# Sorted-edge slots split by phase, and the node table made in three parts, in a one-core GNN and mixture-of-experts kernel

### What is the reference?

```python
x = x + gnn(layernorm(x), rbf=edge_attr_64, factor=edge_weight1, sph0=edge_attr3_5x1, sph1=edge_attr3_3x1, j=dst, i=src)
x = x + moe(layernorm(x))

def gnn(x, ...):
    _x = x @ W_down + b_down                       # 256 -> 64: the node table
    l0_pair = _x[j] * rbf_r * factor_r             # gathered by dst
    agg0 = segment_sum(l0_pair, i, N)              # summed by src
    agg1 = segment_sum(l0_pair[:, None, :] * sph_v1, i, N)
    aggh = segment_sum(l0_pair[:, None, :] * sph_v0, i, N)
    l0 = _x * agg0 @ W_up0 + b_up0
    l1 = sum(square(_x[:, None, :] * agg1 @ W_up1), axis=1)
    lh = sum(square(_x[:, None, :] * aggh @ W_uph), axis=1)
    h = silu(layernorm(concat([l0, l1, lh]) @ W_n1 + b_n1) * ln_g + ln_b)
    return h @ W_n2 + b_n2 + x
```

### What was edited?

- `sorted_edges` becomes two regions. Edges of the first 8 chunks go to 196 buckets of 128 slots, the other edges to 196 buckets of 256 slots; TensorE's running count starts anew at chunk 8. The first region is cleared by one transfer on ScalarE's queue, issued when the first 8 of 25 node tiles are loaded. The second is cleared by 8 transfers of an eighth each on SyncE's queue, one after the loads of each of the chunks 0 to 7, and GpSimd waits for all of them ahead of chunk 8.
- The table is made and stored in three parts of 8, 8 and 9 node tiles. The first part precedes chunk 0; parts 1 and 2 come, on TensorE, VectorE and ScalarE, after the work of chunks 0 and 1. The first two windows need part 0 alone, the next two part 1, all others all parts.
- The input loads on SyncE's queue stand in another order, and each pair of buckets is read back by two transfers, one from each region, instead of one.

The diff, cut (names of semaphores and two lines that clamp the first windows to their part are left out):

```diff
--- before
+++ after
...
-ROWS = NB * CAP
+
+FIRST = 8
+CAP1, CAP2 = L, 2 * L
+ROWS1 = NB * CAP1
+ROWS = ROWS1 + NB * CAP2
+PIECE = NB * CAP2 // FIRST
...
-ZREPS = 84
+ZCOLS = 7 * REC
 WORK = 10632
 BW = PLANES * W
-XGRP = 5
 XBATCH = -(-NT // STEP)
 
 DEPTH = 8
+
+TPARTS = ((0, STEP), (STEP, 2 * STEP), (2 * STEP, NT))
+XPARTS = ((0, STEP // 2), (STEP // 2, STEP), (STEP, 2 * STEP), (2 * STEP, NT - 1))
...
-            for g in range(XGRP):
-                t0, t1 = g * XGRP, min((g + 1) * XGRP, NT - 1)
+            def load_x(g):
+                t0, t1 = XPARTS[g]
                 sp.dma_start(res[:, t0:t1, :], x[t0 * L:t1 * L, :].rearrange("(t p) d -> p t d", p=L)).then_inc(ld_x[g], 16)
-            sp.wait_ge(s["msets"], 1)
-            sp.dma_start(res[0:N_TAIL, NT - 1, :], x[N_FULL:N, :]).then_inc(ld_x[XGRP], 16)
-            sp.dma_start(facs, fac).then_inc(s["ld_edge"], 16)
-            sp.dma_start(sph3, sph_a).then_inc(s["ld_edge"], 16)
-            sp.dma_start(sph5, sph_b).then_inc(s["ld_edge"], 16)
+
+            load_x(0)
+            load_x(1)
...
+            def clear(c):
+                rows = srt[ROWS1 + c * PIECE:ROWS1 + (c + 1) * PIECE, :]
+                sp.dma_start(rows.rearrange("(p a) r -> p (a r)", p=L).rearrange("p (n c) -> p n c", c=ZCOLS),
+                             zeros.unsqueeze(1).broadcast_to([L, PIECE * REC // L // ZCOLS, ZCOLS])).then_inc(s["zfill2"], 16)
+
+            load_near(0, 0)
+            load_near(0, 1)
+            sp.dma_start(facs, fac).then_inc(s["ld_edge"], 16)
+            sp.dma_start(sph3, sph_a).then_inc(s["ld_edge"], 16)
+            sp.dma_start(sph5, sph_b).then_inc(s["ld_edge"], 16)
+            load_rows(0, 0)
+            load_x(2)
+            load_near(0, 2)
+            load_near(0, 3)
+            load_rows(0, 1)
+            load_x(3)
+            sp.wait_ge(s["msets"], 1)
+            sp.dma_start(res[0:N_TAIL, NT - 1, :], x[N_FULL:N, :]).then_inc(ld_x[len(XPARTS)], 16)
+            sp.wait_ge(s["base_set"], 1)
             for par in range(2):
-                load_rows(0, par)
-                load_near(0, 2 * par)
-                load_near(0, 2 * par + 1)
-            sp.wait_ge(s["base_set"], 1)
-            sp.wait_ge(s["tbl3_out"], 16)
-            for n in range(4):
-                load_window(0, n)
-            with sp.Fori(1, CHUNKS // 2) as i:
+                sp.wait_ge(tbl3[par], 16)
+                load_window(0, 2 * par)
+                load_window(0, 2 * par + 1)
+                sp.wait_ge(s["zeros_set"], 1)
+                clear(par)
+            sp.wait_ge(tbl3[2], 16)
+
+            def load_chunk(i, par):
+                load_near(i, 2 * par)
+                load_near(i, 2 * par + 1)
+                load_window(i, 2 * par)
+                load_window(i, 2 * par + 1)
+                load_rows(i, par)
+
+            for c in range(2, FIRST):
+                load_chunk(c // 2, c % 2)
+                clear(c)
+            with sp.Fori(FIRST // 2, CHUNKS // 2) as i:
                 for par in range(2):
-                    load_near(i, 2 * par)
-                    load_near(i, 2 * par + 1)
-                    load_window(i, 2 * par)
-                    load_window(i, 2 * par + 1)
-                    load_rows(i, par)
+                    load_chunk(i, par)
 
             for par in range(2):
                 sp.wait_ge(scat[par], CHUNK * 16 * (CHUNKS // 2))
-            by_pair = srt.rearrange("(b m p s) r -> b p m s r", b=PAIRS, m=2, s=SLOTS)
+            first = srt[0:ROWS1, :].rearrange("(b m p) r -> b p m r", b=PAIRS, m=2)
+            others = srt[ROWS1:ROWS, :].rearrange("(b m p s) r -> b p m (s r)", b=PAIRS, m=2, s=SLOTS - 1)
 
             def load_bucket(i, j):
                 b = i * RING + j
                 if not (isinstance(i, int) and i == 0):
                     sp.wait_ge(s["agg_ps"], b + 1)
-                sp.dma_start(ring[j], by_pair[bass.ds(b, 1), :, :, :, :].rearrange("b p m s r -> (b p) m s r")).then_inc(ld_ring[j], 16)
+                sp.dma_start(ring[j][:, :, 0, :], first[bass.ds(b, 1), :, :, :].rearrange("b p m r -> (b p) m r")).then_inc(ld_ring[j], 16)
+                sp.dma_start(ring[j][:, :, 1:, :].rearrange("p m s r -> p m (s r)"),
+                             others[bass.ds(b, 1), :, :, :].rearrange("b p m r -> (b p) m r")).then_inc(ld_ring[j], 16)
...
-            with gp.Fori(0, CHUNKS // 2) as i:
+            with gp.Fori(0, FIRST // 2) as i:
+                scatter_chunk(i, 0)
+                scatter_chunk(i, 1)
+            gp.wait_ge(s["zfill2"], 16 * FIRST)
+            with gp.Fori(FIRST // 2, CHUNKS // 2) as i:
...
-            for g in range(XGRP + 1):
-                act.wait_ge(ld_x[g], 16)
-            act.dma_start(srt.rearrange("(p a) r -> p (a r)", p=L).rearrange("p (n c) -> p n c", c=zcols),
-                          zeros.unsqueeze(1).broadcast_to([L, ZREPS, zcols])).then_inc(s["zfill"], 16)
+            act.wait_ge(ld_x[0], 16)
+            act.wait_ge(ld_x[1], 16)
+            act.dma_start(srt[0:ROWS1, :].rearrange("(p a) r -> p (a r)", p=L).rearrange("p (n c) -> p n c", c=ZCOLS),
+                          zeros.unsqueeze(1).broadcast_to([L, ROWS1 * REC // L // ZCOLS, ZCOLS])).then_inc(s["zfill"], 16)
 
             for n_, k in (("agg_sb", 1), ("up_sb", 2), ("sil_out", 2), ("th_sb", 1), ("tx_sb", 2), ("g4_sb", 1),
                           ("h_sb", 2), ("mt_sb", 2), ("mh_sb", 2)):
                 act.sem_inc(s[n_], k)
 
-            for t in range(NT):
+            def turned(t):
                 act.wait_ge(s["xn_read"], t + 1)
                 act.activation(xnt[:, t, :, :], ps[1 + t % 2][:, 0:D].rearrange("p (k n) -> p k n", k=2), ACT.Copy).then_inc(s["xt_sb"], 1)
 
-            act.wait_ge(s["tab_sb"], XBATCH)
-            act.dma_start(table3.rearrange("(t p) c -> p t c", p=L), tab3.rearrange("p t j c -> p t (j c)")).then_inc(s["tbl3_out"], 16)
-            act.dma_start(table.rearrange("(t p) c -> p t c", p=L), tab).then_inc(s["tbl_out"], 16)
+            def store_part(g):
+                t0, t1 = TPARTS[g]
+                act.wait_ge(s["tab_sb"], -(-t1 // STEP))
+                act.dma_start(table3[t0 * L:t1 * L, :].rearrange("(t p) c -> p t c", p=L),
+                              tab3[:, t0:t1, :, :].rearrange("p t j c -> p t (j c)")).then_inc(tbl3[g], 16)
...
-            for par in range(2):
-                picks(0, 2 * par)
-                picks(0, 2 * par + 1)
-                fields(0, par)
+            for g in range(len(TPARTS)):
+                if g < 2:
+                    picks(0, 2 * g)
+                    picks(0, 2 * g + 1)
+                    fields(0, g)
+                for t in range(*TPARTS[g]):
+                    turned(t)
+                store_part(g)
+            act.dma_start(table.rearrange("(t p) c -> p t c", p=L), tab).then_inc(s["tbl_out"], 16)
...
-            turn_x0(0)
+            def table_part(g):
+                t0, t1 = TPARTS[g]
+                turn_x0(t0)
+                for t in range(t0, t1):
+                    if t + 1 < t1:
+                        turn_x0(t + 1)
+                    proj(t)
+
             pe.wait_ge(s["ld_w0"], 16 * 4)
-            for t in range(NT):
-                if t + 1 < NT:
-                    turn_x0(t + 1)
-                proj(t)
+            table_part(0)
...
-            chunk(0, 0)
-            chunk(0, 1)
+            for par in range(2):
+                for k in range(2):
+                    ranks(0, par, k)
+                    carry(0, par, k)
+                for k in range(2):
+                    gather(0, 2 * par + k)
+                table_part(par + 1)
             pe.wait_ge(s["tab_sb"], XBATCH)
             for g in range(XBATCH):
                 proj_t(g)
-            with pe.Fori(1, CHUNKS // 2) as i:
+            with pe.Fori(1, FIRST // 2) as i:
                 for par in range(2):
                     chunk(i, par)
+            nc.tensor.matmul(rank, onesf[0:1, :], none[:, :], start=True, stop=True)
+            with pe.Fori(FIRST // 2, CHUNKS // 2) as i:
+                for par in range(2):
+                    chunk(i, par)
...
-            dve.tensor_scalar(capf, srci, float(CAP), float(CAP), ALU.mult, ALU.add)
-            dve.tensor_scalar(posb, srci, float(CAP), None, ALU.mult)
+            early_cols, late_cols = slice(0, FIRST * CHUNK), slice(FIRST * CHUNK, TILES)
+            for to, more in ((capf, 1), (posb, 0)):
+                dve.tensor_scalar(to[:, early_cols], srci[:, early_cols], float(CAP1), float(more * CAP1), ALU.mult, ALU.add)
+                dve.tensor_scalar(to[:, late_cols], srci[:, late_cols], float(CAP2), float(ROWS1 + more * CAP2), ALU.mult, ALU.add)
...
-            for g in range(XGRP):
-                dve.wait_ge(ld_x[g], 16)
-                if g == XGRP - 1:
-                    dve.wait_ge(ld_x[XGRP], 16)
-                for t in range(g * XGRP, (g + 1) * XGRP):
+            def moments(g):
```

(79 more changed lines are left out.)

### What does the profiler show before the change?

One profiled execution on the slowest core, in us unless ns is written; L12 is line 12 of the kernel. 1 busy time (PEld: TensorE's weight loads), 2 busy tenths in 40 slices (PEclk: granted clock), 3 DMA queues, 4 the chain that ended last, 5 costly groups with the idle time before them and its releaser, 6 DMA issues.

```text
span 1343.6 us, 22603 instructions
## 1 busy us (share of the span) xinstructions
PE 741.8 (55%) x6796; PEld 637.6 (47%) x6797; DVE 624.5 (46%) x1684; ACT 428.2 (32%) x1005; POOL 502.2 (37%) x538
## 2 busy tenths in 40 slices
PE   1804222132231322311068999999998607999996
PEld 1703222122221321211045777777776506999896
DVE  7515545354463544634078776776764200111111
ACT  0203312122121221220013556556567303443432
POOL 0003777777777777778601000000001070111111
PEclk9999665565665556655588999999999858999999
DMA  9998443242342333315953222222208041111110
GB/s 325 308 301 236 124 129 116 91 129 87 121 129 78 129 101 107 128 45 114 194 152 82 56 65 65 61 61 68 61 0 282 1 188 58 50 54 45 57 44 28
DMA packets 112774, 150.11 MB, mean 112 GB/s; under 512 B 28498, under 2 KB 75304, under 8 KB 112470
## 3 DMA queue, kind: packets, MB, share of 16 engines
q1 hardware_dynamic: 65414, 88.38, 21.9%
q10 hardware_dynamic: 30608, 35.58, 10.5%
q0 software_dynamic: 16704, 25.54, 5.7%
HBM read 90.93 MB, written 59.15 MB: 112 GB/s over the span
## 4 chain that ended last, share of the span: by engine, by line
PE 41%; POOL 28%; issue 17%; DVE 5%; DMA 4%; ACT 2%; POOLq 1%; SPq 0%; DVEq 0%; ACTq 0%
POOL sorted_edges L462 27%; PE bank L840 15%; PE bank L937 7%; PE bank L795 6%; PE bank L807 4%; DMA pair_table_parts<-arena 3%; PE bank L816 2%; PE bank L833 2%; PE bank L695 1%; PE bank L866 1%; PE bank L711 1%; POOLq L462 1%; PE bank L703 1%; ACT work L622 1%; ACT work L634 1%
## 5 line engine op out<-in xcount | busy, mean ns | idle before, releaser
L462 POOL DMA_INDIRECT sorted_edges<-work x416 | 415.5, 999 | 249.0 <-issue 249.0
L761 PE MATMUL bank<-arena 128*128 128x64 bf16 x1248 | 71.1, 234 | 336.4 <-DVE work L1128 149.1
L761 PEld LDWEIGHTS bank<-arena 128*128 128x128 bf16 x1248 | 65.7, 126 | 341.0 <-ACT arena L559 149.2
L840 PE MATMUL bank<-work,w_sb 128*128 128x128 f32 x1728 | 214.5, 281 | 4.7 <-ACT work L667 2.9
L840 PEld LDWEIGHTS bank<-work,w_sb 128*128 128x128 f32 x1728 | 204.7, 195 | 15.6 <-issue 10.7
L634 ACT ACTIVATE work<-bank,b1c 128x128 f32<-128x128 f32 x432 | 120.0, 376 | 161.0 <-PE bank L840 160.8
L479 POOL TENSOR_SCALAR v<-mv 128x2 f32<-128x2 f32 x27 | 10.5, 387 | 346.9 <-DVE mv L1250 299.7
L795 PE MATMUL bank<-work,arena 128*64 128x144 f32 x1176 | 96.1, 300 | 59.8 <-DVE work L1192 56.2
L572 ACT ACTIVATE work<-work 128x16 f32 (+1 forms) x52 | 8.8, 223 | 372.6 <-DMA sorted_edges<-work 372.6
L1109 DVE TENSOR_TENSOR work<-work 128x48 f32 (+3 forms) x52 | 10.5, 234 | 237.5 <-DMA sorted_edges<-work 237.5
L1192 DVE TENSOR_TENSOR work<-arena 128x864 f32<-128x864 f32 x98 | 103.7, 1058 | 34.5 <-PE bank L795 29.9
(11 more groups left out here) (177 smaller groups left out, 1104.6 us busy)
## 6 DMA issues: line engine op xcount, KB each, us to landing
arena<-in_dst_row SPq DMA_DIRECT2D x52, 512.0 KB, 5.5
sorted_edges<-arena ACTq DMA_DIRECT2D x1, 21756.0 KB, 83.5
arena<-sorted_edges SPq DMA_DIRECT2D x98, 222.0 KB, 2.6
arena<-in_edge_attr SPq DMA_DIRECT2D x26, 512.0 KB
sorted_tokens<-zeros_m ACTq DMA_DIRECT2D x1, 8481.0 KB, 51.6
arena<-in_L_ffn_Wd SPq DMA_DIRECT2D x8, 1024.0 KB, 12.6
work<-sorted_tokens SPq DMA_DIRECT2D x29, 257.0 KB, 2.7
sorted_edges<-work POOLq DMA_INDIRECT x416
```

Of the source, the lines that this page charges most:

```text
L462: gp.indirect_dma_start(out=srt[:, :], out_offset=bass.IndirectOffsetOnAxis(ap=posi[par][:, c:c + 1], axis=0), in_=rec[par][:, c, :], in_o ...
L761: done = nc.tensor.matmul(ps[5 + n % 2][:, t * P:(t + 1) * P], pick[n][:, t, :], xwin[n][:, j, :], start=(j == 0), stop=(j == 2))
L840: done = nc.tensor.matmul(out_[:, m * L:(m + 1) * L], w1_sb[:, k, (lo + m) * L:(lo + m + 1) * L], a[:, k, :], start=(k == 0), stop=(k == 1))
```

### How long did it take before?

| | us |
|---|---|
| median of 3 runs (lowest to highest) | 1341.03 (1339.81 to 1343.2) |
| the profiled execution: its own time | 1345.48 |
| its span in the profile | 1343.6 |
| GpSimd busy in the span | 502.2 (37%) |
| TensorE matmuls busy | 741.8 (55%) |
| VectorE busy | 624.5 (46%) |
| the chain that ended last: share of GpSimd, of it the scatters | 28%, 27% |

### What did the forecast say?

The prediction took the scatters on GpSimd to bound the kernel: from 1341 us, a start 55 us earlier, less gaps of 5 and 13 us, leaves about 37, less 1 or 2 for bucket loads: 1306 us, range 1291 to 1323.

### Faster or slower?

Change in run time: -0.77%.

The changed kernel takes 1329.25 us (median of 5 runs, 1327.43 to 1332.11), against 1339.81 us (median of 5, 1338.02 to 1343.2) for the kernel before on the same chip: a ratio of 0.9923, 95% interval 0.9901 to 0.9945. It is faster by 10.6 us, 0.8%, clear of the noise, but under 2%, so that of the forecast's three outcomes it is "same", to which the forecast gave 0.03. The prediction was 1306 us with a range of 1291 to 1323; the time lies above it, and the gain is under a third of what was forecast.

A forecast was written before the change was run, and what follows sets the result against it.

The forecast's parts named there:

- same: Whole kernel: the outcome of a time less than 2% from that of the kernel before; chance 0.03, against 0.93 for faster.
- The scatters bound the stage, and only an earlier start helps: GpSimd: 416 scatters of 1.31 us each, 21.0 us a chunk, can't go faster, so they have to start sooner.
- The early start comes from the smaller first clear: Ahead of chunk 0: with 7.3 MB of zeros before the table's store, scatters begin near 65 us instead of 120.85.
- the landing of the zeros: ScalarE's queue: the first third of the zeros, about 28 us long, lands at 45 to 55 us.
- The store's issue: First table part: its 8 of 25 tiles, at 1.44 us each, are stored near 48 us; the store lands near 55.
- The gap ahead of chunk 1: Before chunk 1's scatters: the wait for table part 1, its work, store, window and multiply, costs 5 us.
- The gap ahead of chunk 2: Before chunk 2's scatters: waiting for part 2's table work (12 us), store and window (10), multiply (5 to 8) costs 13 us.
- The rival, that the late clears stall the scatters for 56 us: Late clears, 14.5 MB: they stall the scatters for all their 56 us, giving 1362 us; slower had chance 0.04.
- The bucket loads in two halves: Start of the sums: the doubled bucket loads cost 1 or 2 us.

### Why was the prediction right in its direction and wrong in its size?

The main cause, outright: the kernel is faster because only a third of the zeros now stands ahead of the table's store, so that the scatters on GpSimd, which bound this stage, begin at 59.55 us instead of 120.85. It is faster by only 10.6 us because 49.0 of these 61.3 us come back as idle time of GpSimd ahead of chunks 1 (9.3 us) and 2 (39.7 us): the table was cut into parts that are made between these chunks, and ScalarE's program has 17 weight loads between the third part and its work for chunk 2. The forecast's own sum was 55 us sooner, less 18 for the two gaps, less 2 for the bucket loads: 35. Measured, it is 61.3 less 49.0 less 0.9: 11.4.

- **The scatters bound the stage, and only an earlier start helps.** Right. Their pitch of 1.29 us within a chunk is that of before, and the time follows the start of chunk 2: with that at 128.9, 132.3, 144.7, 149.9 and 194.1 us the five versions with the slots apart take 1309.1, 1312.3, 1326.4, 1329.3 and 1374.6 us, each 1179 to 1182 us more.
- **The early start comes from the smaller first clear.** Right, and shown by undoing it: with one clear of all 21.8 MB ahead, slots apart and table in parts as changed, the first scatter begins at 107.04 us and the kernel takes 1374.6 us. That is 47.5 of the 61.3 us. The other 13.8 us stay with the whole clear: it is issued 7.9 us sooner, and the first scatter follows the store's landing by 7.7 instead of 13.7 us. The start was forecast at 65 us and came at 59.55. The term that sets it, the landing of the zeros, was right: forecast at 45 to 55 us, it came at 50.4. The store's issue, put near 48 us, came at 37.94 and did not matter: the store landed at 51.9, 1.5 us behind the zeros. ScalarE's store and its clear share one queue.
- **The gap ahead of chunk 1, forecast at 5 us.** Mis-sized: 9.3 us. In its chain VectorE does the statistics of the third part (79.1 to 85.3 us) ahead of the multiply of chunk 1 at 86.68, though it is chunk 1 that GpSimd waits for. The forecast had only the second part's chain in this gap. TensorE had the rows of chunk 1 at 81.57 us, so the statistics can have cost at most 3.7 us; this is read from the trace, and no run tests it.
- **The gap ahead of chunk 2, forecast at 13 us.** This is the step that failed: the chain was summed as table work, store, window and multiply, and what else ScalarE's program has between the third store and the picks was put at nothing. The gap is 39.7 us. The loop of weight loads stands ahead of the picks of chunk 2 in both kernels, and the change put the third part's store right ahead of it. It holds ScalarE from 104.5 to 132.2 us, and TensorE waits for the turned (transposed) table behind it. With these loads moved to between chunks 11 and 12 the gap is 19.3 us and the kernel takes 1309.1 us, 0.9762 of the kernel before, which is within the range of the forecast. In the kernel before the same move changes nothing (1340.1 us, ratio 1.0006), since ScalarE was through its loads at 128.8 us and chunk 2 began only at 162.39. The 19.3 us that remain are 6 more than forecast. In that run the table work of the third part took 14.8 us, forecast at 12, and the way from the store's issue to the first picked rows 16.5, forecast at 10; 7.03 of them are the rows for the picks, which wait for the third store to land and which the forecast doesn't name. Its terms, 12, 10 and 5 to 8, also add up to 27 to 30 us and not to 35.
- **The rival, that the late clears stall the scatters for 56 us.** Wrong: beside the clears 97 scatters ran in 126 us, against 98 before. Nor do the clears make the gap ahead of chunk 2: with them kept away from it it is still 34.95 us, and the time, 1326.4 us, can't be told from the change's own; with no late clear at all it is 36.65 us.
- **The bucket loads in two halves, forecast at 1 to 2 us.** Nearly right: from the start of the last scatter to VectorE's first work on a bucket it is 13.0 us (654.35 to 667.34), and was 12.1. Of these 0.9 us 0.7 are the last scatter's own landing (8.27 us, and 7.59 before).

The Trainium skill (DMA: Bandwidth & Descriptors, Issuing engines are not separate DMA queues) calls the time that an engine needs to start a DMA usually small beside the transfer. Here it was not small where it mattered: a load of 0.5 KB held ScalarE for 4.49 of the 11.5 us to its landing, and 17 loads held it for 27.7 us, and for 21.7 us without the clears.

Taken apart, the smaller first clear is the good part, and the table in parts, as far as these runs show, costs time only together with the place of the weight loads. With the small first clear kept and the table made whole ahead of chunk 0, no gap is left and the kernel takes 1312.3 us, although its first scatter begins at 90.90 us. With the table in parts and the weight loads moved it takes 1309.1 us; the intervals of the two ratios overlap (0.9758 to 0.9818 and 0.9734 to 0.9791). The whole table with the loads moved as well was not run. Why single issues take 4 to 6 us stays open. The clears alone don't explain it, since 5.06 us were measured for the load of 0.5 KB without them; its size doesn't either, since it took 0.35 us in the kernel before and 0.37 us when moved to 296.89 us.

### What carries over to other kernels?

An earlier start of a bounding engine is worth only what its second and third pieces of work can follow: forecast the start of each until the pace is steady, not of the first alone. For each of them go through the whole program of every engine on its chain between two steps, transfers that the engine only issues included, since work that was hidden behind the old schedule (here 17 weight loads) can come to stand in the way of the new one. Undo the parts of a change one at a time: here the one that seemed to help the earliest start, the table in parts, cost 17 us as ScalarE's program stood.

### What did the runs show of the hardware that was not expected?

Issuing a transfer can hold the issuing engine for much of the time that its queue needs for what stands ahead, and need not. In the kernel before, ScalarE's timeline shows the table's two stores:

```profile
65.18 26.91 ACTq L547 DMA_DIRECT2D pair_table_parts<-arena  x1
...
92.12 11.99 ACTq L548 DMA_DIRECT2D pair_table<-arena  x1
```

The engine was held for 26.91 and 11.99 us by two issues; the zeros ahead of them, 21.8 MB, landed at 102.9 us. With the whole clear put back into the changed kernel, the issue of the first part's store held it for 49.30 us. Behind 7.3 MB of zeros the same issue held it for only 1.28 us, though the store took 13.96 us to land:

```profile
37.94 1.28 ACTq L586 DMA_DIRECT2D pair_table_parts<-arena  x1
```

Where between these two the engine begins to be held, no run shows. And a scatter's pace on GpSimd did not depend on the load of the DMA engines: 1.29 us from one to the next at a DMA share of 0.34, of 0.62 and of 0.87. The one long scatter near the end, of 6.4 us, is the 391st in every one of these runs.
